# Attention whitening kernel: row and column groups of a chunk's aggregation issued in turn instead of one half after the other

## The chip, the cores and the metric

The kernel runs on one core of a Trainium2 chip. The metric is device time in microseconds (us) of one execution. The profile, the times and the trace come from that one core, so there is no second core to compare with. TensorE is called PE, VectorE DVE, ScalarE ACT, GpSimd POOL and SyncE SP. SP and ACT issue the DMAs; the SP queue is q1 in the profile, the ACT queue is q10.

## The reference

The input `x` has 8 samples of 512 channels on a 96 x 96 grid. Layer 0 is a criss-cross attention, cut here to what matters:

```python
q, k, v = conv1x1(x, wq, bq), conv1x1(x, wk, bk), conv1x1(x, wv, bv)
e_row = einsum('ncyx,ncyi->niyx', q, k)          # along the pixel's row
e_col = einsum('ncyx,ncix->niyx', q, k)          # along its column, own pixel masked
attn  = softmax(concatenate([e_row, e_col], axis=1), axis=1)
a_row, a_col = attn[:, :96], attn[:, 96:]
out = einsum('niyx,ncyi->ncyx', a_row, v) + einsum('niyx,ncix->ncyx', a_col, v)
y = gamma * out + x
```

Layer 1 whitens `y`: the mean and the 16 x 16 covariance of each group of 16 channels over all pixels of all samples, a Cholesky factor, and its inverse applied to every pixel.

## The kernel before, in words

Each of the 8 samples passes through a projection to q and k, energies and exponentials, a projection to v (36 tiles of 256 pixels, each stored to `v_dram` by ACT), and then the **aggregation**, the stage that the change touches. After the last sample a tail solves the whitening and applies it.

The 512 output channels are 4 **chunks** of 128 (`cc`, `KC` = 4). A chunk is aggregated in 24 **groups** (`a`, `2 * NG` = 24). A group takes 8 lines (`R` = 8) of 96 pixels: a **row group** 8 rows of the grid, a **column group** 8 columns. For a group:

- SP loads its part of v from `v_dram` into one of `VS` = 6 slots (`load_v`, L312 to L319; two slots each in the buffers `xt`, `xs` and `vbuf`, in this order). Both kinds carry 384 KB to 96 partitions. A row group is read as 8 pieces of 512 bytes for each partition, a column group as one piece of 4096 bytes.
- PE makes 24 matmuls (`aggregate`, L959 to L971: 8 lines, three terms each) into one of two PSUM places (`agg_lines(a % 2)`).
- DVE scales them and adds them into the accumulator `acc4`, which lies in `qk` (`accumulate`, L773 to L786), and so frees the PSUM place (`pair_free`).

PE waits for its load (`v_loaded`) and for the DVE's work on the group two before. A load waits until PE has read the group six before (`pair_ready`), so loads run up to six groups ahead.

Between the groups of chunk `cc` the kernel finishes chunk `cc - 1`. PE transposes one 512-pixel block after each group from `a` = 1 to 18 (`turn`, L973) and forms its Gram product from `a` = 4 to 21 (`products`, L983); ACT and DVE each evacuate a block (L597, L790). ACT also stores the finished chunk to `y_dram` in 6 pieces of 768 KB (L591), one per three blocks. When a piece is stored, SP loads into its place the residual `x` of the chunk that will use this buffer next (`load_residual`, L321 to L325, 6 pieces of 768 KB for chunks 2 and 3). The table `RES` puts these loads behind the v loads 10, 13, 16, 19, 22 and 25 of the chunk before, counted from that chunk's first load; the last comes behind the second load of the chunk that needs it. ACT adds the bias to each piece in place (L603) and counts it in `biased`. Only then may DVE add to the piece.

The accumulator is stored row by row, so a row group writes within one piece (two groups to a piece), and a column group writes in all six. Before the change chunks 2 and 3 therefore wait piece by piece (L782).

At the start of a sample's aggregation three conditions stand ahead of the loads on SP. The first two loads need the projection's inputs read; the third needs the `xs` buffer free; the fifth and sixth go to `vbuf`, the staging buffer of the v stores, and need all stores of v landed (`v_stored`).

Of the kernel before, what the change touches and what calls it, by code (L numbers as in the profile page):

```python
# [8 lines left out]
def criss_cross_whitening_kernel(nc, x, wq_t, bq, wk_t, bk, wv_t, bv, gamma, out):  # L9
# [9 lines left out]
    N, C, H, W = x.shape  # L19
# [5 lines left out]
    NT = HW // TP  # L25
# [4 lines left out]
    R = 8  # L30
    NG = H // R
# [19 lines left out]
    PAIR_A = PAIR_V + NT  # L51
    PAIR_USES = PAIR_A + KC * 2 * NG
# [11 lines left out]
    V_FIRST = 2  # L64
    SUMS = 2 * NG // (D_STAT - V_FIRST)
    Y_PIECE = 3 * TB
    YP = HW // Y_PIECE
# [4 lines left out]
    BIASED = NT - V_FIRST + (KC - 2) * (HW // (3 * TB))  # L72
# [9 lines left out]
    v_rows = v_dram[:, :, :, :, :].rearrange("n k (y x) h c -> n k x y (h c)", x=W)  # L82
    v_cols = v_dram[:, :, :, :, :].rearrange("n k (y x) h c -> n k y x (h c)", x=W)
# [6 lines left out]
    with ctx:  # L90
# [56 lines left out]
        att_parts = att[0:H, :, :].bitcast(F16).rearrange("p o (l h i) -> p (o l) h i", h=2, i=H)  # L147
# [39 lines left out]
        pair_free = sem("pair_free")  # L187
# [16 lines left out]
        biased = sem("biased")  # L204

        v_stored = [sem(f"v_stored{u}") for u in range(2)]
# [59 lines left out]
        def place(i):  # L266
            if i < KEPT:
                return N - 1, KC - 2 + i // FN, i % FN
            return (i - KEPT) // TPN, (i - KEPT) % TPN // FN, i % FN

        block = ctx.enter_context(nc.Block())

        @block.sync
        def _(sp):
# [9 lines left out]
            with sp.Fori(0, N) as n:  # L284
                def load_x(t, u):
                    sp.dma_start(xt[:, u, :, :], x_px[n, :, :, ds(t * TP, TP)]).then_inc(x_loaded[u], 16)


                for u in range(QS):
                    sp.wait_ge(pair_free, n * PAIR_USES + 2)  # L290
                    sp.dma_start(xq[:, u, :, :], x_px[n, :, :, u * TQ:(u + 1) * TQ]).then_inc(xq_loaded[u], 16)

                for a, b in ((1, 2), (2, NQ // QS)):
                    with sp.Fori(a, b) as j:
                        for u in range(QS):
                            sp.wait_ge(x_seen, n * NQ + j * QS + (u + 1 - QS))
                            sp.wait_ge(qk_ready, n * NQ + j * QS + (u + 1 - QS))
                            sp.dma_start(xq[:, u, :, :], x_px[n, :, :, ds((j * QS + u) * TQ, TQ)]).then_inc(xq_loaded[u], 16)
                    if a == 1:
                        for u in range(V_FIRST):  # L300
                            sp.wait_ge(unit_read, n * UNITS + (SUB * u + SUB))
                            load_x(u, u)

                with sp.Fori(V_FIRST // 2, NT // 2) as j:
                    for u in range(2):
                        sp.wait_ge(unit_read, n * UNITS + j * (2 * SUB) + (SUB * u + SUB))
                        sp.wait_ge(biased, (j * 2 + u) + n * BIASED + 1)
                        load_x(j * 2 + u, u)
                def load_v(a):
                    cc, g = divmod(a, 2 * NG)  # L310
                    if a >= VS:
                        sp.wait_ge(pair_ready, n * PAIR_READY + (READY_A + a - VS + 1))  # L312
                    elif a == 2:
                        sp.wait_ge(unit_read, n * UNITS + (UNITS + 4))
                    elif a == 4:
                        for u in range(2):
                            sp.wait_ge(v_stored[u], n * (8 * NT) + (8 * NT + 16))
                    lines = (v_rows, v_cols)[g // NG][n, cc, :, g % NG * R:(g % NG + 1) * R, :]
                    sp.dma_start(vin[a % VS][0:H, :, :], lines).then_inc(v_loaded[a % VS], 16)  # L319

                def load_residual(cc, p):  # L321
                    sp.wait_ge(bank_ready, n * BANK_USES + (BANK_G + (cc - 2) * NB + p * 3 + 5))
                    sp.wait_ge(y_stored[cc % 2][p], n * (KC // 2 * 16) + 32)
                    sp.dma_start(qk[:, cc % 2, p * Y_PIECE:(p + 1) * Y_PIECE],
                                 x_px[n, :, cc, p * Y_PIECE:(p + 1) * Y_PIECE]).then_inc(acc_loaded[p], 16)  # L325

                sp.wait_ge(xs_lo, n * UNITS + UNITS)
                sp.wait_ge(biased, n * BIASED + (4 + NT - V_FIRST))
                for u in range(2):
                    sp.wait_ge(v_stored[u], n * (8 * NT) + (160 + 16))  # L330
                for a in range(KC * 2 * NG):
                    load_v(a)
                    if a in RES:
                        load_residual(*RES[a])
# [303 lines left out]
        def _(dve):  # L638
# [24 lines left out]
            with dve.Fori(0, N) as n:  # L663
# [71 lines left out]
                for t in range(V_FIRST, D_STAT):  # L735
                    for e in range(SUMS):
                        o, g = divmod((t - V_FIRST) * SUMS + e, NG)
# [34 lines left out]

                def accumulate(cc, a):  # L773
                    cu = cc % 2
                    o, g = divmod(a, NG)
                    if o == 0 and cc < 2:
                        dve.wait_ge(biased, n * BIASED + (4 + NT - V_FIRST))
                    elif o == 0:
                        dve.wait_ge(biased, n * BIASED + (4 + NT - V_FIRST + (cc - 2) * YP + g * YP // NG + 1))
                    elif g == 0:  # L780
                        dve.wait_ge(pair_free, n * PAIR_USES + (PAIR_A + 2 + (2 * cc + 1) * NG))
                    dve.wait_ge(pair_ready, n * PAIR_READY + (READY_A + cc * 2 * NG + a + 1))  # L782
                    l = g * R
                    dst = acc4[:, cu, l:l + R, :] if o == 0 else acc4[:, cu, :, l:l + R]
                    part = agg_lines(a % 2) if o == 0 else agg_lines(a % 2).rearrange("p r y -> p y r")
                    nc.vector.scalar_tensor_tensor(dst, part, v_down, dst, ALU.mult, ALU.add).then_inc(pair_free, 1)  # L786
# [80 lines left out]
        def _(pe):  # L867
# [17 lines left out]
            with pe.Fori(0, N) as n:  # L885
# [36 lines left out]
                for e in range(2 * NG):  # L922
                    o, g = divmod(e, NG)
# [34 lines left out]
                            last.then_inc(bank_ready, 1)  # L958

                def aggregate(cc, a):  # L960
                    v = a % VS
                    if cc == 0 and a == 0:
                        pe.wait_ge(bank_free, n * BANK_USES + (BANK_G + 2))
                    pe.wait_ge(v_loaded[v], n * (KC * 2 * NG // VS * 16) + (cc * (2 * NG // VS) + a // VS + 1) * 16)
                    pe.wait_ge(pair_free, n * PAIR_USES + (PAIR_A + cc * 2 * NG + a + 1))
                    for r in range(R):
                        for i, (vh, ah) in enumerate(((1, 0), (0, 1), (0, 0))):
                            last = nc.tensor.matmul(agg_lines(a % 2)[:, r, :],  # L968
                                                    vin[v][0:H, r, vh * P:(vh + 1) * P],
                                                    att_parts[:, a * R + r, ah, :], start=i == 0, stop=i == 2)  # L970
                    last.then_inc(pair_ready, 1)  # L971

                def turn(cc, b):  # L973
# [49 lines left out]
            for i in range(KEPT):  # L1023
                n, cc, f = place(i)
# [4 lines left out]
            for i in range(KEPT + (N - 1) * TPN, TILES):  # L1029
                n, cc, f = place(i)  # L1030
# [24 lines left out]
```

## Time and profile before

| what | value |
|---|---|
| median of the runs | 5813.54 us (3 runs, 5811.03 to 5815.63) |
| the profiled execution | 5812.15 us |
| its span, first to last instruction | 5810.2 us |
| PE matmul busy | 5041.3 us (87%) |
| DVE busy | 3022.3 us (52%) |
| ACT busy | 2169.4 us (37%) |
| DMA | 1305.38 MB, mean 225 GB/s |
| granted TensorE clock, mean | 0.891 |

Busy time is the union of an engine's instructions. The page also cuts the span in 40 slices; a sample takes a little more than 4 of them, and the last 6 or so are the tail. The DMA share of a stretch is the time of all packets over the time of 16 engines, and it can pass 1, because an engine's packets overlap.

### The profile page before, as it was taken

The page shows a single profiled execution, that of the slowest core. Times are in us where ns is not written, and L with a number is a line of the kernel's source. Part 1 is how long each engine was busy: PE and PEld are TensorE (multiplying, and loading weights), DVE is VectorE, ACT ScalarE, POOL GpSimd, SP SyncE. Part 2 cuts the span into 40 slices and gives each one's busy share as a digit, 9 for nine tenths or more (in the row PEclk, how much of TensorE's full clock was granted, in tenths as well). Part 3 has the DMA queues.
Part 4 walks back from the last instruction along what each step waited for, and adds up shares of the span by engine and source line. Part 5 has one row for each costly group of instructions (what it writes and reads, how often), then busy time and mean ns, then how long its engine had stood idle before and what let it go on. Part 6 is the DMA issues. An engine that isn't in the chain of part 4 may idle for free.

```text
span 5810.2 us, 117765 instructions
## 1 busy us (share of the span) xinstructions
PE 5041.3 (87%) x41538; PEld 4107.3 (71%) x41538; DVE 3022.3 (52%) x3879; ACT 2169.4 (37%) x3311; POOL 1248.0 (21%) x1067
## 2 busy tenths in 40 slices
PE   8997999789987999799988998899978998777777
PEld 6777688777777677778777777767776877733333
DVE  6445663566455643566356644564356635543333
ACT  3442345233533344224523353334422452323333
POOL 1540036002520054003600252004500360000000
PEclk8898979887998889897988799888989798889999
DMA  5369835993589636983599358963698259979999
GB/s 179 120 186 278 262 89 166 266 280 101 165 226 268 202 115 179 281 264 89 160 262 276 118 160 218 286 202 109 180 275 275 82 162 254 270 300 428 428 428 399
DMA packets 843016, 1305.38 MB, mean 225 GB/s; under 512 B 39600, under 2 KB 728272, under 8 KB 810832
## 3 DMA queue, kind: packets, MB, share of 16 engines
q1 hardware_dynamic: 633712, 823.32, 50.8%
q10 hardware_dynamic: 208864, 476.15, 21.9%
q8 instruction: 281, 4.60, 0.4%
q14 instruction: 159, 1.30, 0.1%
HBM read 826.91 MB, written 453.55 MB: 220 GB/s over the span
## 4 chain that ended last, share of the span: by engine, by line
issue 57%; PE 14%; POOL 13%; DMA 11%; POOLq 2%; DVE 1%; SPq 1%; DVEq 0%; ACT 0%; ACTq 0%
DMA att<-y_dram 9%; POOL xs L394 8%; PE pair L933 5%; POOL pbuf L402 5%; PE bank L933 3%; PE bank L1016 2%; PE pair L1016 1%; PE pair L893 1%; PE pair L968 1%; DMA vbuf<-v_dram 1%; DMA xs<-v_dram 1%; DVE att L731 1%; POOLq L402 1%; POOLq L393 1%; PE gram_ps L988 0%
## 5 line engine op out<-in xcount | busy, mean ns | idle before, releaser
L893 PE MATMUL pair<-wv_hi,xs 128*128 128x512 f32 x4608 | 1517.9, 401 | 106.0 <-POOL xs L394 79.0
L394 POOL TENSOR_TENSOR xs<-xt,xs 128x512 fp32r<-128x512 f32 x576 | 769.7, 1344 | 3126.6 <-ACT xs L452 3125.1
L786 DVE SCALAR_TENSOR_TENSOR qk<-pair,cst,qk 128x768 f32<-128x768 f32 x768 | 781.0, 1017 | 739.2 <-PE pair L968 737.5
L893 PEld LDWEIGHTS pair<-wv_hi,xs 128*128 128x128 f32 x4608 | 877.7, 190 | 346.1 <-POOL xs L394 129.5
L667 DVE SCALAR_TENSOR_TENSOR vbuf<-pair,cst,vbuf 128x512 f16<-128x512 f32 x576 | 405.8, 746 | 1029.7 <-ACT vbuf L465 1029.6
L893 PE MATMUL pair<-wv_lo,xs 128*128 128x512 f32 x2304 | 911.4, 396 | 0.0
L452 ACT CAST xs<-xt 128x512 fp32r<-128x512 f32 x576 | 377.1, 656 | 734.9 <-DMA xt<-x 423.1
L597 ACT ACTIVATE ytr<-bank,cst 128x512 f16<-128x512 f32 x384 | 262.9, 687 | 1009.2 <-PE bank L978 510.9
L902 PE MATMUL bank<-att,wqk 128*128 128x384 f32 x1536 | 515.1, 498 | 43.1 <-issue 43.1
L893 PEld LDWEIGHTS pair<-wv_lo,xs 128*128 128x128 f32 x2304 | 439.5, 191 | 82.9
L968 PE MATMUL pair<-att,vbuf 96*128 96x96 f16 x6144 | 346.9, 220 | 151.6 <-DMA vbuf<-v_dram 148.3
L855 DVE TENSOR_SCALAR att<-pair,cst 128x384 f32<-128x384 f32 x384 | 237.1, 617 | 461.9 <-PE pair L1016 419.5
L902 PEld LDWEIGHTS bank<-att,wqk 128*128 128x128 f32 x1536 | 297.1, 195 | 250.9 <-issue 59.6
L968 PE MATMUL pair<-att,xs 96*128 96x96 f16 x6144 | 362.8, 225 | 118.7 <-DMA xs<-v_dram 114.4
L1016 PE MATMUL bank<-att,vbuf 128*128 128x384 f32 x720 | 303.2, 503 | 164.1 <-DMA att<-y_dram 164.1
L968 PEld LDWEIGHTS pair<-att,vbuf 96*128 96x128 f16 x6144 | 314.0, 106 | 170.4 <-issue 150.5
L968 PEld LDWEIGHTS pair<-att,xs 96*128 96x128 f16 x6144 | 330.2, 109 | 143.0 <-issue 113.4
L968 PE MATMUL pair<-att,xt 96*128 96x96 f16 x6144 | 368.9, 228 | 66.3 <-DVE att L675 36.6
L687 DVE TENSOR_REDUCE xmax<-att 128x1536 f32 x192 | 332.1, 1750 | 150.3 <-DMA att<-x 110.8
L623 ACT ACTIVATE att<-bank,cst 128x384 f32<-128x384 f32 x384 | 221.5, 581 | 479.2 <-DMA out<-att 328.4
L968 PEld LDWEIGHTS pair<-att,xt 96*128 96x128 f16 x6144 | 336.0, 111 | 83.6 <-issue 72.4
L933 PE MATMUL pair<-qk 64*96 64x96 f16 x3072 | 382.7, 301 | 10.1 <-DVE vbuf L667 7.3
(140 smaller groups left out, 6801.3 us busy)
## 6 DMA issues: line engine op xcount, KB each, us to landing
att<-x SPq DMA_DIRECT2D x192, 768.0 KB, 5.8
xt<-x SPq DMA_DIRECT2D x288, 512.0 KB, 4.4
v_dram<-vbuf ACTq DMA_DIRECT2D x288, 512.0 KB, 5.1
y_dram<-qk ACTq DMA_DIRECT2D x192, 768.0 KB, 8.2
out<-att ACTq DMA_DIRECT2D x128, 1152.0 KB, 18.6
att<-y_dram SPq DMA_DIRECT2D x120, 1152.0 KB, 17.9
xt<-v_dram SPq DMA_DIRECT2D x256, 384.0 KB, 9.1
xs<-v_dram SPq DMA_DIRECT2D x256, 384.0 KB, 9.2
```

The lines of the kernel that those rows point to most:

```text
L394: pool.tensor_tensor(xs[:, q, 1, :, :], xt[:, u, :, q::SUB], xs[:, q, 0, :, :].bitcast(F32), ALU.subtract).then_inc(xs_lo, 1)
L402: pool.tensor_tensor(pstage[:, v, :, :], att_lines[:, ds(l, RT), :], factor[:, ds(l, RT)].unsqueeze(2).broadcast_to([H, RT, H]), ALU.mult) ...
L452: nc.scalar.copy(xs[:, q, 0, :, :], xt[:, u, :, q::SUB]).then_inc(xs_hi, 1)
L597: nc.scalar.activation(ytr_slots[u][:, :, 0:P], turn_ps[u].rearrange("p (s c) -> p s c", c=P), ACT.Copy, scale=y_up).then_inc(bank_high, 1)
L667: last = nc.vector.scalar_tensor_tensor(vout[:, u, :, q, 1, :], pair[:, u, q, :].rearrange("p (k c) -> p k c", c=P), v_up, vout[:, u, :, q ...
L687: nc.vector.tensor_reduce(xmax[:, ds(j * QS + u, 1)], xq[:, u, :, :], AX.XY, ALU.max, apply_absolute_value=True).then_inc(x_seen, 1)
L786: nc.vector.scalar_tensor_tensor(dst, part, v_down, dst, ALU.mult, ALU.add).then_inc(pair_free, 1)
L893: last = nc.tensor.matmul(pair[:, u, q, :], lhs, rhs, start=i == 0, stop=i == len(terms) - 1)
L902: last = nc.tensor.matmul(bank[:, u % 2, 0:TQ], wqk[:, k, :], xq[:, u, k, :], start=k == 0, stop=k == KC - 1)
L933: last = nc.tensor.matmul(agg_lines((e + 2) % 3)[0:H, r, :], qk_line(q, o, l), qk_line(k, o, l), start=i == 0, stop=i == 2)
L968: last = nc.tensor.matmul(agg_lines(a % 2)[:, r, :], vin[v][0:H, r, vh * P:(vh + 1) * P], att_parts[:, a * R + r, ah, :], start=i == 0, st ...
L1016: nc.tensor.matmul(dst, wmat[:, cc, :], src[:, (2 * b + e) * FB:(2 * b + e + 1) * FB], start=True, stop=True).then_inc(fin_ready[e], 1)
```

## The change

One function, `turn_of`, maps the position `a` of a group within its chunk to its kind `o` (0 row, 1 column) and its number `g`. Before, positions 0 to 11 are the row groups and 12 to 23 the column groups. After, even positions are row groups and odd ones column groups. Loads, matmuls and accumulations all use it. Three waits change with it.

```diff
+        def turn_of(a):
+            return a % 2, a // 2
...
                 def load_v(a):
-                    cc, g = divmod(a, 2 * NG)
+                    cc, o, g = a // (2 * NG), *turn_of(a % (2 * NG))
                     if a >= VS:
                         sp.wait_ge(pair_ready, n * PAIR_READY + (READY_A + a - VS + 1))
+                    if a == 1:
+                        for u in range(2):
+                            sp.wait_ge(v_stored[u], n * (8 * NT) + (8 * NT + 16))
                     elif a == 2:
                         sp.wait_ge(unit_read, n * UNITS + (UNITS + 4))
-                    elif a == 4:
-                        for u in range(2):
-                            sp.wait_ge(v_stored[u], n * (8 * NT) + (8 * NT + 16))
-                    lines = (v_rows, v_cols)[g // NG][n, cc, :, g % NG * R:(g % NG + 1) * R, :]
+                    lines = (v_rows, v_cols)[o][n, cc, :, g * R:(g + 1) * R, :]
...
                 def accumulate(cc, a):
                     cu = cc % 2
-                    o, g = divmod(a, NG)
-                    if o == 0 and cc < 2:
-                        dve.wait_ge(biased, n * BIASED + (4 + NT - V_FIRST))
-                    elif o == 0:
-                        dve.wait_ge(biased, n * BIASED + (4 + NT - V_FIRST + (cc - 2) * YP + g * YP // NG + 1))
-                    elif g == 0:
-                        dve.wait_ge(pair_free, n * PAIR_USES + (PAIR_A + 2 + (2 * cc + 1) * NG))
+                    o, g = turn_of(a)
+                    if a == 0:
+                        dve.wait_ge(biased, n * BIASED + (4 + NT - V_FIRST + max(cc - 1, 0) * YP))
+                    else:
+                        dve.wait_ge(pair_free, n * PAIR_USES + (PAIR_A + 2 + 2 * cc * NG + a))
...
                 def aggregate(cc, a):
+                    o, g = turn_of(a)
...
-                                                    att_parts[:, a * R + r, ah, :], start=i == 0, stop=i == 2)
+                                                    att_parts[:, o * H + g * R + r, ah, :], start=i == 0, stop=i == 2)
```

A column group reads pixels of every row of the grid, so the first one needs every v store landed; the wait moves from position 4 to position 1. Since a column group writes in every piece of the accumulator, the first group of chunks 2 and 3 now waits for all six pieces. And since neighbours in the order now write the same pixels, each accumulation waits for the one before it to be complete.

**The first loads of a sample on SP.** These are SP's rows at the start of the aggregation, before the change; `96x8x256` is a row group's load.

```order
L319 DMA xt<-v_dram 96x8x256
L319 ISA
L319 DMA xt<-v_dram 96x8x256
L314 REGISTER_ALU
L319 ISA [waits unit_read]
L319 DMA xs<-v_dram 96x8x256
L319 ISA
L319 DMA xs<-v_dram 96x8x256
L317 REGISTER_ALU
L319 ISA [waits v_stored1,v_stored0]
L319 DMA vbuf<-v_dram 96x8x256
```

The same place after the change; `96x2048` is a column group's load.

```order
L322 DMA xt<-v_dram 96x8x256
L318 REGISTER_ALU
L322 DMA xt<-v_dram 96x2048 [waits v_stored1,v_stored0]
L320 REGISTER_ALU
L322 ISA [waits unit_read]
L322 DMA xs<-v_dram 96x8x256
L322 ISA
L322 DMA xs<-v_dram 96x2048
L322 ISA
L322 DMA vbuf<-v_dram 96x8x256
```

Four loads stood ahead of the wait for the v stores; now one does.

**The first groups of chunk 2 on DVE.** Before, from the last work on chunk 0's Gram sums on: `L786` is an accumulation, `L790` the low part of a transposed block.

```order
L797 SCALAR_TENSOR_TENSOR gram_sb<-gram_ps,cst,gram_sb 128x256
L779 REGISTER_ALU
L782 REGISTER_ALU [waits biased]
L786 SCALAR_TENSOR_TENSOR qk<-pair,cst,qk 128x768 [waits pair_ready]
L782 REGISTER_ALU [waits biased]
L786 SCALAR_TENSOR_TENSOR qk<-pair,cst,qk 128x768 [waits pair_ready]
L779 REGISTER_ALU
L782 REGISTER_ALU [waits biased]
L786 SCALAR_TENSOR_TENSOR qk<-pair,cst,qk 128x768 [waits pair_ready]
L790 SCALAR_TENSOR_TENSOR ytr<-bank,cst,ytr 128x4x128 [waits bank_high]
```

The same place after the change; `128x96x8` is a column group's accumulation.

```order
L798 SCALAR_TENSOR_TENSOR gram_sb<-gram_ps,cst,gram_sb 128x256
L780 REGISTER_ALU
L783 REGISTER_ALU [waits biased]
L787 SCALAR_TENSOR_TENSOR qk<-pair,cst,qk 128x768 [waits pair_ready]
L782 REGISTER_ALU
L783 REGISTER_ALU [waits pair_free]
L787 SCALAR_TENSOR_TENSOR qk<-pair,cst,qk 128x96x8 [waits pair_ready]
L782 REGISTER_ALU
L783 REGISTER_ALU [waits pair_free]
L787 SCALAR_TENSOR_TENSOR qk<-pair,cst,qk 128x768 [waits pair_ready]
L791 SCALAR_TENSOR_TENSOR ytr<-bank,cst,ytr 128x4x128 [waits bank_high]
```

The first accumulation of the chunk is the only one that waits for `biased`, now with the count of all six pieces, and every later one waits for DVE's own `pair_free`.

## Rows read from the trace of the kernel before

**Rows 1.** Page, the span in 40 slices: what the DMA engines moved

```profile
GB/s 179 120 186 278 262 89 166 266 280 101 165 226 268 202 115 179 281 264 89 160 262 276 118 160 218 286 202 109 180 275 275 82 162 254 270 300 428 428 428 399
```

**Rows 2.** Windows, halves of chunks 0 to 2: length, PE/PEld/DVE/ACT/POOL busy, PEclk, DMA share, GB/s

```profile
403.80:425.30 21.50, 17.89 (x289) 16.83 (x286) 12.19 (x12) 0.00 (x0) 0.00 (x0) 0.76 1.03 225
425.30:441.60 16.30, 13.89 (x281) 12.25 (x281) 12.21 (x12) 0.00 (x0) 0.00 (x0) 1.00 1.08 258
442.20:468.70 26.50, 21.84 (x379) 20.56 (x380) 17.99 (x22) 6.97 (x11) 0.00 (x0) 1.00 1.11 295
468.70:506.60 37.90, 27.90 (x411) 26.00 (x408) 18.16 (x23) 12.85 (x13) 0.00 (x0) 0.81 1.05 286
507.40:538.10 30.70, 24.58 (x367) 23.54 (x365) 18.00 (x22) 8.34 (x11) 0.00 (x0) 0.83 1.08 299
538.10:573.70 35.60, 27.66 (x414) 25.44 (x413) 18.18 (x23) 12.94 (x13) 0.00 (x0) 0.84 1.05 268
```

**Rows 3.** Timeline of SP at the start of sample 0's aggregation (start, length, count)

```profile
393.24 0.92 SPq L319 DMA_DIRECT2D xt<-v_dram  x2
396.58 0.90 SPq L319 DMA_DIRECT2D xs<-v_dram  x2
404.59 0.90 SPq L319 DMA_DIRECT2D vbuf<-v_dram  x2
```

**Rows 4.** DMA issues of 404 to 405 us: size, us to landing

```profile
vbuf<-v_dram SPq DMA_DIRECT2D x1, 384.0 KB, 3.7
```

**Rows 5.** DMA issues of 396 to 400 us: the last two v stores

```profile
v_dram<-vbuf ACTq DMA_DIRECT2D x2, 512.0 KB, 5.2
```

**Rows 6.** Busy time by windows of 2 us within chunk 0

```profile
403.00:405.00 2.00, 2.00 (x29) 2.00 (x27) 1.02 (x1) 0.00 (x0) 0.00 (x0) 0.50 0.25 88
408.00:410.00 2.00, 1.68 (x36) 1.39 (x32) 1.73 (x3) 0.00 (x0) 0.00 (x0) 1.00 1.20 229
418.00:420.00 2.00, 1.75 (x23) 1.76 (x24) 1.02 (x1) 0.00 (x0) 0.00 (x0) 0.50 1.14 253
```

**Rows 7.** Timeline of ACT, start of chunk 3 (last residual piece)

```profile
578.98 1.57 ACT L603 ACTIVATE qk<-qk,cst 128x1536 f32<-128x1536 f32 x1 [7.92 <-DMA qk<-x]
```

**Rows 8.** Timeline of DVE, start of chunk 3

```profile
575.10 1.02 DVE L786 SCALAR_TENSOR_TENSOR qk<-pair,cst,qk 128x768 f32<-128x768 f32 x1 [0.89 <-PE pair L968]
...
582.77 1.02 DVE L786 SCALAR_TENSOR_TENSOR qk<-pair,cst,qk 128x768 f32<-128x768 f32 x1 [4.47 <-PE pair L968]
```

**Rows 9.** Timeline of PE, third group of chunk 3

```profile
580.63 2.10 PE L968 MATMUL pair<-att,xs 96*128 96x96 f16 x24 [2.50 <-DMA xs<-v_dram]
```

**Rows 10.** Timeline of ACT, start of chunk 2

```profile
510.82 1.57 ACT L603 ACTIVATE qk<-qk,cst 128x1536 f32<-128x1536 f32 x1 [7.27 <-DMA qk<-x]
```

**Rows 11.** Timeline of DVE, chunk 2

```profile
507.41 1.02 DVE L786 SCALAR_TENSOR_TENSOR qk<-pair,cst,qk 128x768 f32<-128x768 f32 x1 [0.39 <-PE pair L968]
...
514.02 1.02 DVE L786 SCALAR_TENSOR_TENSOR qk<-pair,cst,qk 128x768 f32<-128x768 f32 x1 [3.67 <-PE pair L968]
...
526.30 1.02 DVE L786 SCALAR_TENSOR_TENSOR qk<-pair,cst,qk 128x768 f32<-128x768 f32 x1 [0.35 <-PE pair L968]
...
528.33 1.02 DVE L786 SCALAR_TENSOR_TENSOR qk<-pair,cst,qk 128x768 f32<-128x768 f32 x1 [0.35 <-PE pair L968]
```

**Rows 12.** Timeline of PE, twelfth group of chunk 2

```profile
534.99 2.10 PE L968 MATMUL pair<-att,vbuf 96*128 96x96 f16 x24 [3.68 <-DMA vbuf<-v_dram]
```

**Rows 13.** Groups of instructions: all accumulations

```profile
L786 DVE SCALAR_TENSOR_TENSOR qk<-pair,cst,qk 128x768 f32<-128x768 f32 x768 | 781.0, 1017 | 739.2 <-PE pair L968 737.5
```

**Rows 14.** Waits in total: us, times, longest

```profile
DVE qk L786 <- PE pair L968: 737.5, 691, 6.7
...
DVE ytr L790 <- ACT ytr L597: 36.9, 88, 1.0
```

**Rows 15.** Timeline of SP, start of chunk 3

```profile
571.59 7.40 SPq L319 DMA_DIRECT2D vbuf<-v_dram  x2
```

**Rows 16.** Busy time by windows, just before the third group of chunk 3

```profile
579.00:581.00 2.00, 0.37 (x5) 0.38 (x6) 0.00 (x0) 2.00 (x2) 0.00 (x0) 0.50 0.67 145
```

## The prediction

> **What bounds the kernel now.** I read the slices of the page first. The GB/s line repeats a pattern eight times, and in each sample two neighbouring slices of 145 us stand highest, in the first at 278 and 262 [rows 1]. By the program this is the aggregation; its chunks 0 to 2 alone last from 403.8 to 573.7 us in sample 0 [rows 2]. The view by windows then shows its halves in sample 0 [rows 2]. The columns to read there are the length, DVE busy and the DMA share. DVE is busy for 18 us of halves that last 26 to 38 us, and PE's time is not full either, so neither is the bound over a whole half. The DMA share is 1.03 to 1.11 in every half. The column halves of chunks 1 and 2, which carry the v loads, the stores of y and the residual loads together, are the longest (37.9 and 35.6 us). So up to the end of chunk 2 the length is that of the transfers. What counts is then when the stream of v loads starts, and whether the DMA engines ever run dry.
>
> In chunk 0 nothing runs but v loads. In a stretch of row loads alone the rate is 229 GB/s, so a row group (384 KB, 0.393 MB) takes 1.72 us [rows 6]. The column half moves 258 GB/s, so a column group takes 1.52 us [rows 2]. The mean is 1.62 us.
>
> **First term, the head start.** SP issues four loads, at 393.24 and 396.58 us and just behind, and then holds until the stores of v have landed. The fifth load goes out at 404.59 [rows 3] and lands 3.7 us later [rows 4]. From 403 to 405 us the DMA engines have almost nothing to do: share 0.25, 88 GB/s [rows 6]. The four early loads are thus a real lead: PE works through them while the engines refill. After the change one load is ahead of the wait and five more come behind it. The second load goes out when the fifth does now. So every group from the fifth on lands three loads later: 3 x 1.62 = 4.9 us for each sample. Can the three missing loads speed up the stores that they ran beside? The last two stores land 5.2 us after issue [rows 5], while the engines are nearly empty from 403 us on, so little of this is queueing; I choose 0.1 us for what comes back, and keep 0.3 for the bound. That is 4.8 us, 8 x 4.8 = 38 us. PE can't make this up, because behind it every half to the end of chunk 2 is at the pace of the transfers [rows 2], and each load waits on the one before in the same queue. The bounds: 3 x 1.52 less 0.3 is 4.3 us, 34 in all. If row loads among column loads cost as much as SP's issue holds suggest (two issues in 3.7 us each, half of the 7.40 of [rows 15]), the three missing loads (two column, one row) cost 2 x 1.52 + 3.7 = 6.7 us, 54 in all.
>
> **Second term, all pieces first.** In chunk 3 the last bias activation starts at 578.98 and takes 1.57 us: the six pieces are ready at 580.55 [rows 7]. The chunk's first accumulation starts at 575.10 now [rows 8]. After the change it stands for 5.45 us, and queued behind it on DVE are the second accumulation, the third and the first transposed block; PE has two PSUM places and may go two groups ahead. But PE is short of a load anyway: its third group starts at 580.63 after idling for DMA [rows 9]. With the change it can start when the first accumulation ends, 580.55 + 1.02 = 581.57, some 0.1 later with the semaphore. The delay is 1.0 us, not 5.45. The load that PE waited for is then long there. In chunk 2 the pieces are ready at 510.82 + 1.57 = 512.39 [rows 10], 4.98 us behind the first accumulation at 507.41, and the third could start at 512.39 + 1.02 for the first and 2.1 for PE's third group at its slow clock [rows 9], 515.5 instead of 514.02 [rows 11]. These 1.5 us or less are swallowed: the twelfth group of that chunk waits 3.68 us for its own load [rows 12], which hangs on the queue and not on PE. In chunk 3 no such gap follows, so I count 1.0 us for each sample, 8 us. The bounds are nothing and the full 5.45 + 4.98 = 10.4 us, 83 in all.
>
> **What I cost at nothing.** Each later accumulation waits for the one before. DVE idles 739 us before the 768 accumulations, and 691 of them are released by PE [rows 13, 14], so the one before has long ended. For the other 77 I bound the wait by that of the low parts on ACT, 36.9 / 88 = 0.42 us [rows 14]: at most 32 us were the cover gone. The matmuls keep their number and shape. The accumulations keep their number, and one of 768 elements takes 1017 ns in the group that holds both kinds [rows 13]. Mixing row and column loads in one queue I cost at nothing too: a window in which row loads give way to column loads moves 253 GB/s, between 229 and 258 [rows 6, 2], so a mixture runs at the mean of its parts. The bounds of this are the two pure rates: if all 96 loads took 1.52, it would give back 48 x 0.20 = 9.6 us a sample, 77 in all; if all took 1.72, the same would be lost.
>
> Here two statements of the Trainium skill can be set beside the rows. "DMA: Bandwidth & Descriptors", section "Anatomy of one DMA", fits a transfer as 2.0 us fixed and the bytes at 436 GB/s. A load would take 0.9 us of streaming by it, and the first term would be estimated at 8 x 3 x 0.9 = 22 us instead of 38. The rows show 1.5 to 1.7 us, so the trace doesn't agree, and the row is used.
>
> The same page, section "Specifications", puts line rate at transfers of 512 bytes and more. By that rule both kinds would cost alike, and their order would not matter. The rows have 229 against 258 GB/s.
>
> **Sum.** 38 + 8 = 46 us. The profiled execution took 5812.15 us (span 5810.2), so it would take 5858; the median of the runs lies 1.4 above it, so 5860 there, 0.8% slower.
>
> **The rivals.** *The full price of the six pieces.* If in chunks 2 and 3 the third load is there when the first accumulation would start, PE stands for the whole 10.4 us, and the time is 5814 + 38 + 83 = 5935. It decides once that load lands some 5 us sooner, for instance because half the loads behind the residual are dearer or cheaper. Against it: the last residual piece stands ahead of this load in the same queue, so they move together.
>
> *The lead is not on the path.* If the groups of chunks 1 and 2 that go at 2.03 us [rows 11] are bound by PE, they could absorb the lateness of chunk 0. What is left is the second term or less: 5814 + 0 to 8, which is no measurable difference. For it: four or five groups in the row halves do run at this pace. Against: the share in these halves is still 1.08 to 1.11 [rows 2], so the transfers lose no time there that could be won back.
>
> *Faster: SP is freed.* A row load has 768 pieces, a column load 96. SP's queue holds only so many, and two issues take 7.40 us at the start of chunk 3 [rows 15]. Before the third group lands there the engines are down to 145 GB/s at a share of 0.67 [rows 16]. With half of the pieces in any six loads, SP might never be held, and loads and residuals would go out earlier. If the row halves of chunks 1 and 2 then ran at 2.03 us a group, 12 x 2.03 = 24.4 us in place of 26.5 and 30.7, this would give back 8.4 us a sample, 67 in all: 5860 - 67 = 5793. It decides at 46 / 8 = 5.8 us a sample. Against: a full queue is no empty engine, and over these halves the share is above 1.
>
> **How the numbers follow.** A measurement of this kernel can tell about 0.2%, 12 us, from no change. The forecast has 0.60, the full price 0.10, the lead off the path 0.10, SP freed 0.13, and 0.07 is for a mixture that is dearer than its parts. Slower is 0.60 + 0.10 + 0.07 = 0.77, same 0.10, faster 0.13. The forecast's own range is 34 + 0 to 54 + 8 x (1.0 + 1.5) = 74, that is 5848 to 5888. The range for 8 in 10 goes down to 5805, which takes in the lead off the path and part of SP freed, and up to 5905, short of the full price.
>
> **What the profile after would show.** The first term: the second load issued at the v stores' landing, PE idle some 4 us behind its first group, and chunk 0 longer by about 5 us from its first accumulation to its last. The second: the first accumulation of chunks 2 and 3 released by ACT's bias, 5 us late, with the third only 1 us late. Against SP freed: issues of 0.3 us everywhere would show the release, and unchanged lengths of chunks 1 and 2 that it brings nothing. I am wrong if chunks 1 to 3 change by more than a few us, since I hold their transfers to be the same work in another order.

## The result, and the profile after

| | median | runs | profiled execution, span |
|---|---|---|---|
| before | 5813.54 us | 5, 5810.45 to 5826.13 | 5812.15, 5810.2 |
| after | 5846.79 us | 5, 5839.07 to 5857.33 | 5846.79, 5845.0 |

The changed kernel is slower: ratio 1.0062, interval 1.0051 to 1.0073, that is 36 us (30 to 42). The forecast was 5860 with a range from 5805 to 5905.

Times below are ratios to runs of the kernel before on the same chip, turned to us with 5813.5. Those runs had medians of 5802.6, 5817.4 and 5811.7 in the three sessions, so ratios can be compared, medians can't. The figures in brackets are 95% intervals.

**The start of a sample's aggregation.** The timeline of SP after, sample 0 (start, length, count), answers to [rows 3]:

```profile
393.90 9.16 SPq L322 DMA_DIRECT2D xt<-v_dram  x2
403.31 0.92 SPq L322 DMA_DIRECT2D xs<-v_dram  x2
404.41 0.89 SPq L322 DMA_DIRECT2D vbuf<-v_dram  x2
405.58 3.54 SPq L322 DMA_DIRECT2D xt<-v_dram  x2
```

The first row merges the one early load with the second, which ends the row at 403.06 and so was issued some 0.3 us before that, at 402.7. The first accumulation starts at 404.30, so this load goes out 1.6 us ahead of it. The fifth load of before went out 0.8 us behind the first accumulation, which starts at 403.79. Against that common mark the second load now goes out 2.4 us sooner than the fifth did. The DMA issues of 396 to 400.5 us show why; compare [rows 5].

```profile
v_dram<-vbuf ACTq DMA_DIRECT2D x2, 512.0 KB, 2.9
```

The last two stores of v land 2.9 us after issue, not 5.2. It is the same in all eight samples: 2.9 us after, 4.7 to 5.4 before, with the stores issued at the same distance from the first accumulation. The prediction had looked for queueing in the window from 403 us on, when it was over. The windows that tell are those before it. Kernel before (columns as in [rows 2]):

```profile
399.00:401.00 2.00, 0.00 (x0) 0.00 (x0) 0.61 (x3) 0.86 (x2) 0.00 (x0) 0.84 1.10 363
401.00:403.00 2.00, 1.35 (x18) 1.36 (x19) 0.43 (x2) 0.00 (x0) 0.00 (x0) 0.50 1.13 340
```

And after:

```profile
400.00:402.00 2.00, 0.00 (x0) 0.00 (x0) 1.03 (x3) 0.86 (x2) 0.00 (x0) 0.65 0.71 241
402.00:404.00 2.00, 1.84 (x24) 1.85 (x24) 0.00 (x0) 0.00 (x0) 0.00 (x0) 0.50 0.33 54
408.00:410.00 2.00, 2.00 (x28) 2.00 (x27) 1.02 (x1) 0.00 (x0) 0.00 (x0) 0.50 1.13 250
```

Before, the stores shared full engines with the early loads; after, they have them nearly alone. The timeline of PE after shows the hole that is left, 2.27 us where the prediction has some 4:

```profile
402.16 2.10 PE L970 MATMUL pair<-att,xt 96*128 96x96 f16 x24 [4.57 <-DVE att L678]
406.53 2.10 PE L970 MATMUL pair<-att,xt 96*128 96x96 f16 x24 [2.27 <-DMA xt<-v_dram]
```

**The start of chunk 3.** ACT, DVE and PE of sample 0 after, which answer to [rows 7 to 9]:

```profile
583.85 1.57 ACT L606 ACTIVATE qk<-qk,cst 128x1536 f32<-128x1536 f32 x1 [8.29 <-DMA qk<-x]
```

```profile
585.54 2.16 DVE L787 SCALAR_TENSOR_TENSOR qk<-pair,cst,qk 128x768 f32<-128x768 f32 x2 [5.98 <-ACT qk L606]
588.76 1.02 DVE L787 SCALAR_TENSOR_TENSOR qk<-pair,cst,qk 128x768 f32<-128x768 f32 x1 [1.05 <-PE pair L970]
```

```profile
586.62 2.10 PE L970 MATMUL pair<-att,xs 96*128 96x96 f16 x24 [4.35 <-DVE qk L787]
```

The first accumulation is now released by ACT's last bias, and PE's third group by that accumulation: 585.54 + 1.02 = 586.56, and it starts at 586.62. Before, the same group waited for its load.

**By halves.** Windows of sample 0 after, each from the end of the group before to the end of its twelfth or twenty-fourth group: chunk 0, chunk 1 and chunk 2, two rows each.

```profile
404.30:427.10 22.80, 17.65 (x281) 16.69 (x282) 12.21 (x12) 0.00 (x0) 0.00 (x0) 0.72 1.11 261
427.10:443.60 16.50, 14.16 (x287) 12.72 (x285) 12.21 (x12) 0.00 (x0) 0.00 (x0) 0.98 1.12 258
443.60:469.00 25.40, 22.25 (x389) 20.77 (x386) 17.96 (x23) 6.89 (x11) 0.00 (x0) 1.00 1.08 311
469.00:510.40 41.40, 28.78 (x412) 26.75 (x413) 18.10 (x23) 12.90 (x13) 0.00 (x0) 0.79 1.08 265
510.40:539.70 29.30, 25.70 (x391) 24.84 (x389) 18.77 (x25) 8.44 (x12) 0.00 (x0) 0.84 1.03 285
539.70:579.10 39.40, 28.17 (x409) 25.96 (x406) 18.13 (x23) 12.83 (x13) 0.00 (x0) 0.81 1.08 275
```

Against [rows 2] the second half of chunk 1 has grown from 37.9 to 41.4 us and its rate has fallen from 286 to 265 GB/s. It now holds row loads beside stores and residual loads. Chunk 0 is 39.3 us long here against 37.8, so 1.5 us longer and not the 5 that the prediction gives as a sign.

One sample scatters by 1 to 3 us, so lengths are better read over all eight. The view by windows sums them: eight windows, each from the end of one chunk's last accumulation to the end of the next one's. The sums follow for chunk 0 (from its first accumulation), 1, 2 and 3, first those of before, then those of after.

```profile
sum 310.02, PE 261.67 PEld 243.12 DVE 195.27 ACT 0.00 POOL 0.00; mean PE 32.71 PEld 30.39 DVE 24.41 ACT 0.00 POOL 0.00
...
sum 515.52, PE 406.09 PEld 377.16 DVE 288.77 ACT 158.52 POOL 0.00; mean PE 50.76 PEld 47.15 DVE 36.10 ACT 19.82 POOL 0.00
...
sum 558.37, PE 428.81 PEld 401.66 DVE 293.79 ACT 170.21 POOL 0.00; mean PE 53.60 PEld 50.21 DVE 36.72 ACT 21.28 POOL 0.00
...
sum 407.49, PE 375.48 PEld 358.97 DVE 293.15 ACT 110.73 POOL 0.00; mean PE 46.93 PEld 44.87 DVE 36.64 ACT 13.84 POOL 0.00
```

```profile
sum 323.60, PE 250.62 PEld 230.13 DVE 195.41 ACT 0.00 POOL 0.00; mean PE 31.33 PEld 28.77 DVE 24.43 ACT 0.00 POOL 0.00
...
sum 531.15, PE 404.43 PEld 374.22 DVE 288.75 ACT 158.41 POOL 0.00; mean PE 50.55 PEld 46.78 DVE 36.09 ACT 19.80 POOL 0.00
...
sum 547.33, PE 422.09 PEld 396.70 DVE 294.06 ACT 170.12 POOL 0.00; mean PE 52.76 PEld 49.59 DVE 36.76 ACT 21.26 POOL 0.00
...
sum 414.01, PE 375.77 PEld 362.12 DVE 293.45 ACT 110.63 POOL 0.00; mean PE 46.97 PEld 45.27 DVE 36.68 ACT 13.83 POOL 0.00
```

That is +13.6, +15.6, -11.0 and +6.5 us, 24.7 in all. The remaining 10 us of the 34.8 between the two spans lie outside the aggregation, in code that is the same in both. Over all fourteen profiled kernels the time outside it runs from 4016 to 4029 us (4019 before, 4029 after), so this is scatter.

How far a chunk scatters can be read in the kernel before and in those of the experiments below that keep the chunk's order and its wait for the pieces. The sums then run from 302.4 to 310.7 us in chunk 0, from 507.3 to 516.5 in chunk 1, from 550.0 to 559.5 in chunk 2 and from 399.7 to 408.3 in chunk 3 (six to eight profiles each, with full residual loads). By these bands chunk 0 and chunk 1 of the changed kernel stand clear above, chunk 3 stands above by 5.7 us, and chunk 2 is 2.7 us below. So the profiles give the shape of the loss, and the timed ratios its size.

### The profile page after: what moved, and what is told of

Same layout as the page of the kernel before. It is cut to its first block, busy times and chain, and to the rows that moved or that the text cites. A ratio compares the mean times of both kernels' runs of the same rounds, so it can differ in the third digit from the quotient of the medians.

```text
span 5845.0 us, 118389 instructions
## 1 busy us (share of the span) xinstructions
PE 5023.2 (86%) x41538; PEld 4088.9 (70%) x41538; DVE 3021.0 (52%) x3879; ACT 2168.1 (37%) x3311; POOL 1246.3 (21%) x1067
## 4 chain that ended last, share of the span: by engine, by line
issue 58%; PE 14%; POOL 13%; DMA 11%; POOLq 2%; DVE 1%; SPq 0%; ACT 0%; DVEq 0%; ACTq 0%
DMA att<-y_dram 9%; POOL xs L397 8%; PE pair L934 5%; POOL pbuf L405 5%; PE bank L934 3%; PE bank L1018 2%; PE pair L1018 1%; PE pair L894 1%; PE pair L970 1%; DMA xt<-v_dram 1%; DVE att L734 1%; POOLq L405 1%; DMA qk<-x 1%; POOLq L396 1%; PE gram_ps L990 0%
## 5 line engine op out<-in xcount | busy, mean ns | idle before, releaser
L970 PE MATMUL pair<-att,xs 96*128 96x96 f16 x6144 | 374.7, 229 | 167.7 <-DMA xs<-v_dram 106.4
L970 PE MATMUL pair<-att,xt 96*128 96x96 f16 x6144 | 354.4, 223 | 96.5 <-DMA xt<-v_dram 54.1
L970 PE MATMUL pair<-att,vbuf 96*128 96x96 f16 x6144 | 331.2, 215 | 121.9 <-DMA vbuf<-v_dram 111.8
L970 PEld LDWEIGHTS pair<-att,xt 96*128 96x128 f16 x6144 | 321.3, 108 | 116.7 <-issue 91.5
L970 PEld LDWEIGHTS pair<-att,vbuf 96*128 96x128 f16 x6144 | 299.6, 103 | 139.8 <-issue 122.5
```

What stands on the lines that cost most here:

```text
L970: last = nc.tensor.matmul(agg_lines(a % 2)[:, r, :], vin[v][0:H, r, vh * P:(vh + 1) * P], att_parts[:, o * H + g * R + r, ah, :], start=i ...
```

## The experiments

"Chunk n alternates" means that the order and the waits of the change are used in that chunk alone. A tuple `ALT` names the chunks that alternate (`HYB` and `MIXED` serve the last experiment):

```python
def turn_of(cc, a):
    if cc in HYB:
        return MIXED[a]
    return (a % 2, a // 2) if cc in ALT else divmod(a, NG)
```

Where chunk 1 gets another order, or runs with small residual loads, a table `ORDERS` lists the order of its groups instead:

```python
def turn_of(cc, a):
    return ORDERS[cc][a] if cc in ORDERS else divmod(a, NG)
```

In all of them the changed chunk also has the wait of each accumulation for the one before it.

**The wait for the v stores alone.**

```diff
+                    if a == 1:
+                        for u in range(2):
+                            sp.wait_ge(v_stored[u], n * (8 * NT) + (8 * NT + 16))
                     elif a == 2:
                         sp.wait_ge(unit_read, n * UNITS + (UNITS + 4))
-                    elif a == 4:
-                        for u in range(2):
-                            sp.wait_ge(v_stored[u], n * (8 * NT) + (8 * NT + 16))
```

> Order of the groups as before; only the wait for the v stores moves from the fifth load to the second. In the profile after the change the last v stores landed 2.9 us after issue and not 5.2, so the second load went out 2.2 us earlier than the fifth did. Theory 1 (head start less the relief of the stores): three row loads of 1.72 us less 2.2 us is 3 us a sample, 22 to 25 us in all, and the last two v stores again land in 2.9 us. Theory 2 (the term as the prediction sized it, with no relief): 38 us. Theory 3 (the lead was never on the path): within 6 us of the kernel before.

Measured: 1.0048 (1.0031 to 1.0065), 28 us (18 to 38). The stores again land in 2.9 us, by the DMA issues of the same stretch, and chunk 0 sums to:

```profile
sum 335.33, PE 263.08 PEld 244.62 DVE 195.34 ACT 0.00 POOL 0.00; mean PE 32.88 PEld 30.58 DVE 24.42 ACT 0.00 POOL 0.00
```

335.33 - 310.02 = 25.3 us. The head start is a term of its own, and the relief of the stores is part of it. Without that relief it would have been 38, at the very end of the interval. That the lead is off the path is refuted.

**All pieces first.**

```diff
-                        dve.wait_ge(biased, n * BIASED + (4 + NT - V_FIRST + (cc - 2) * YP + g * YP // NG + 1))
+                        dve.wait_ge(biased, n * BIASED + (4 + NT - V_FIRST + (cc - 1) * YP))
```

> Order as before; only the row groups of chunks 2 and 3 wait for all six residual pieces instead of piece by piece. Theory 1: the first accumulation of both chunks starts 5 us later, but the third, which waits for its load, only about 1 us, and chunk 2 takes that back: 0 to 8 us slower. Rival (full price of the pieces): 10 us a sample, 80 us slower.

Measured: 1.0014 (1.0004 to 1.0025), 8 us (2 to 15). The waits in total show how little of a wait reaches the end:

```profile
DVE qk L786 <- PE pair L968: 638.4, 664, 6.2
...
DVE qk L786 <- ACT qk L603: 101.6, 16, 7.6
```

DVE stands 101.6 us in 16 waits for ACT, and almost all of it is taken from its waits for PE, which fall from the 737.5 us of [rows 14] by 99.1. The full price is refuted. The profile also puts the cost where the prediction does. Chunk 3 sums to 416.07 us, 8.6 above before and above the band of 399.7 to 408.3, and chunk 2 with 559.1 stays within its own:

```profile
sum 416.07, PE 374.91 PEld 359.51 DVE 292.36 ACT 110.63 POOL 0.00; mean PE 46.86 PEld 44.94 DVE 36.55 ACT 13.83 POOL 0.00
```

**Chunk 0 alternates, the others don't.**

```diff
+        ALT, HYB = (0,), ()
```

> Only chunk 0 alternates (with the wait for the v stores at its second load); chunks 1 to 3 are as before. Theory 1: chunk 0 ends 1.7 us later in the changed kernel's profile than in that of before, so 8 x 1.7 = 14 us, at most the 22 us of the head start. Rival (mixing in the queue is itself dearer or cheaper): the difference to the run with the wait alone leaves the band of -10 to +5 us.

Measured: 1.0033 (1.0021 to 1.0045), 19 us (12 to 26). Chunk 0:

```profile
sum 329.26, PE 258.38 PEld 238.30 DVE 195.35 ACT 0.00 POOL 0.00; mean PE 32.30 PEld 29.79 DVE 24.42 ACT 0.00 POOL 0.00
```

It is 6 us less than with the wait alone, and the changed kernel's chunk 0 is 12 less. By time the difference is 9 us less, with overlapping intervals. So a mixed queue is not dearer in chunk 0, where nothing but v loads runs, and perhaps a little cheaper.

**Chunks 1 to 3 alternate, chunk 0 doesn't.**

```diff
+        ALT, HYB = (1, 2, 3), ()
```

> Chunks 1 to 3 alternate, chunk 0 is as before with its four early loads. Between the two profiles chunk 1 grew by 2.0 us a sample, chunk 2 shrank by 1.4, chunk 3 grew by 0.8. Theory 1 (head start is most of the cost): 8 x 1.4 = 11 us slower. Rival (the order itself is what costs): 25 us or more. Rival (a mixed queue is cheaper and only the head start hid it): 0 or faster.

Measured: 1.0032 (1.0019 to 1.0045), 19 us (11 to 26), more than I expected; the interval reaches both the 11 us and the 25 of the rival. The two parts add up to the whole: 19 + 19 = 38, against 36. About half of the loss is therefore not in the start of a sample. Eight of this half are the wait for the pieces; some 11 are left, with an interval of about 1 to 20.

**Chunk 1 alone alternates.**

```diff
+        ALT, HYB = (1,), ()
```

> Only chunk 1 alternates; chunk 0 keeps its four early loads, chunks 2 and 3 are as before. When chunks 1 to 3 alternated, chunk 1 took 66.4 us against 64.4: its first half 1.8 us shorter, its second 3.8 longer. Theory A (the dear row loads move from the half that has only stores beside them, and that PE paces at 2.0 us a group, into the half that also carries the residual loads, which the transfers pace): chunk 1 again 2.0 us longer, 16 us in all. Rival B (chunk 1 is longer because chunks 2 and 3 or the late start of the chunk after change it): chunk 1 within 0.5 us of 64.4 and the time within 5 us of before.

Measured: 1.0011 (1.0001 to 1.0021), 6 us (1 to 12). Chunk 1:

```profile
sum 528.80, PE 409.51 PEld 379.75 DVE 288.80 ACT 158.52 POOL 0.00; mean PE 51.19 PEld 47.47 DVE 36.10 ACT 19.81 POOL 0.00
```

The profile gives 13.3 us more than before, just beyond what the runs allow. But chunk 1 is longer in all four profiled kernels with full residual loads in which it alternates: 528.8 to 531.5 us for the eight samples, against 507.3 to 516.5 in the eight in which it doesn't. So the sign holds. Part of it may come back behind: chunk 2 of this kernel, in its old order, sums to 551.4 us, 7.0 less than before, though within its band.

**Chunk 1, columns first.**

```diff
+        ORDERS = {1: [(1 - a // NG, a % NG) for a in range(2 * NG)]}
```

> Only chunk 1 is changed: its twelve column groups come first and its twelve row groups last, so nothing is mixed in the queue, but every dear row load now lies in the half with the residual loads. Theory A (where the row loads lie counts): worse than alternating, chunk 1 some 4 us longer than 64.4, about 30 us in all. Rival C (mixing the two kinds in one queue is what costs): chunk 1 within 1 us of 64.4 and no difference in time.

Measured: 0.9978 (0.9966 to 0.9990), 13 us faster than before (6 to 20). Chunk 1:

```profile
sum 507.99, PE 405.30 PEld 376.67 DVE 288.88 ACT 158.52 POOL 0.00; mean PE 50.66 PEld 47.08 DVE 36.11 ACT 19.82 POOL 0.00
```

My theory fell here. All dear row loads lie beside the residual loads, and the chunk is 7.5 us shorter in sum, not 30 longer. It is not the place of the row loads that makes an alternating chunk 1 longer. Of the versions that compute the whole this is the fastest. But 507.99 us is no less than the 507.3 of a kernel with rows first (the one with the added wait of the accumulations, below), and that wait is in this run too. So the runs don't show whether the gain comes from the order at all.

**Chunk 1, alternating first half, unmixed second half.**

```diff
+        ORDERS = {1: [(a % 2, a // 2) for a in range(NG)] + [(0, g) for g in range(NG // 2, NG)] + [(1, g) for g in range(NG // 2, NG)]}
```

> Only chunk 1 is changed. Its first twelve groups alternate; the second twelve are six row groups and then six column groups. So each half holds the same six row and six column loads as when the chunk alternates, but the half with the residual loads is not mixed group by group. Chunk 1 took 64.4 us rows first, 63.5 columns first, 66.1 to 66.4 alternating. Theory C (mixing beside the residual loads is what costs): 64 to 64.7 us, no slower than before. Theory A' (which half holds how many rows counts): 66 us, 0.1 to 0.3% slower like the chunk that alternates.

Measured: 1.0009 (1.0000 to 1.0018), 5 us (0 to 10). Chunk 1:

```profile
sum 515.49, PE 402.04 PEld 373.04 DVE 288.65 ACT 158.51 POOL 0.00; mean PE 50.25 PEld 46.63 DVE 36.08 ACT 19.81 POOL 0.00
```

By the profile the chunk is as long as before, which speaks for mixing in its second half as the cost. The view by windows of the halves says where. The first half sums to 225.6 us with twelve row groups (before) and to 194.1 with none (columns first); with six of them it takes 210.5 here and 209.7 to 214.5 in the four alternating kernels, which is close to 209.9, the mean of the two pure halves. The second halves follow, of before (no row groups), of columns first (twelve), of this run (six, unmixed) and of the run in which chunk 1 alone alternates (six, mixed):

```profile
sum 289.88, PE 215.69 PEld 199.27 DVE 145.09 ACT 103.40 POOL 0.00; mean PE 26.96 PEld 24.91 DVE 18.14 ACT 12.92 POOL 0.00
sum 313.85, PE 227.94 PEld 208.97 DVE 145.16 ACT 103.29 POOL 0.00; mean PE 28.49 PEld 26.12 DVE 18.14 ACT 12.91 POOL 0.00
sum 305.01, PE 219.74 PEld 201.80 DVE 145.05 ACT 103.33 POOL 0.00; mean PE 27.47 PEld 25.23 DVE 18.13 ACT 12.92 POOL 0.00
sum 314.87, PE 224.89 PEld 206.65 DVE 145.16 ACT 103.42 POOL 0.00; mean PE 28.11 PEld 25.83 DVE 18.14 ACT 12.93 POOL 0.00
```

The mean of the pure halves is 301.9. Unmixed the half takes 3 us more, mixed 13 (up to 20 in the other three alternating kernels). The half without row groups scatters from 284.4 to 295.8 in six profiles, which moves the mean by 3 us at most. By time the two versions can't be told apart (5 and 6 us), so the profiles alone carry this.

**Small residual loads, without and with an alternating chunk 1.** In both, part of the residual is left out of chunks 2 and 3.

```diff
-                    sp.dma_start(qk[:, cc % 2, p * Y_PIECE:(p + 1) * Y_PIECE],
-                                 x_px[n, :, cc, p * Y_PIECE:(p + 1) * Y_PIECE]).then_inc(acc_loaded[p], 16)
+                    sp.dma_start(qk[:, cc % 2, p * Y_PIECE:p * Y_PIECE + 128],
+                                 x_px[n, :, cc, p * Y_PIECE:p * Y_PIECE + 128]).then_inc(acc_loaded[p], 16)
```

> Order as before; the residual loads carry 128 of a piece's 1536 columns, so that part of the residual is left out, with every wait in place. It is the partner of the next run. Chunks 1 and 2 move 4.7 MB less each; at the 335 GB/s or so of such stretches that is 8 to 14 us a chunk: 5590 to 5690 us.

> The same small residual loads (that part of the residual is left out), with chunk 1 alternating. Theory C with the residual loads as partner (a row load mixed with them is what is dear): chunk 1 as long as in the run before it, within 0.5 us. Rival (mixing costs beside the stores of y or alone): again 1.5 to 2 us longer, 12 to 16 us in time.

Measured: 0.9445 (0.9431 to 0.9459) and 0.9461 (0.9449 to 0.9473). The gain of 323 us is far more than I expected from their bytes (4.3 MB in each of the two chunks rather than the 4.7 above, since a twelfth of each load stays). Chunk 1 of the first and then of the second:

```profile
sum 400.06, PE 357.70 PEld 336.33 DVE 288.35 ACT 160.59 POOL 0.00; mean PE 44.71 PEld 42.04 DVE 36.04 ACT 20.07 POOL 0.00
```

```profile
sum 403.84, PE 357.17 PEld 335.50 DVE 288.68 ACT 161.04 POOL 0.00; mean PE 44.65 PEld 41.94 DVE 36.08 ACT 20.13 POOL 0.00
```

The chunk grows by 3.8 us in sum when it alternates, against 13.3 with full residual loads. By the profiles this points to the residual loads as partner. The times do not: the ratios differ by 0.0016, 9 us, with overlapping intervals, which is no less than the 6 us (1 to 12) with full residual loads. It stays undecided.

**Chunk 2 alone alternates.**

```diff
+        ALT, HYB = (2,), ()
```

> Only chunk 2 alternates. When chunks 1 to 3 did, chunk 2 took 68.0 us against 69.8. Theory A (its first half loses the long wait before the twelfth group, its second half pays for the row loads, and the two differ by what chunk 1 left in the queue): 1 to 2 us shorter a sample, 8 to 14 us faster than before, if chunk 1 as before leaves it the same start. Rival (the gain was only the other face of the longer chunk 1): no difference, or slower by the wait for the pieces, 8 us.

Measured: 1.0015 (1.0002 to 1.0027), 9 us slower (1 to 16). The chunk sums to:

```profile
sum 560.66, PE 432.27 PEld 404.41 DVE 294.12 ACT 170.12 POOL 0.00; mean PE 54.03 PEld 50.55 DVE 36.77 ACT 21.26 POOL 0.00
```

The 11 us that chunk 2 seemed to win in the changed kernel are not there. They stand in one more profile, that of the kernel whose chunks 1 to 3 alternate, but not in that of the last experiment, whose chunks 1 to 3 are the same:

```profile
sum 544.20, PE 420.52 PEld 394.88 DVE 293.98 ACT 170.22 POOL 0.00; mean PE 52.57 PEld 49.36 DVE 36.75 ACT 21.28 POOL 0.00
sum 562.26, PE 423.47 PEld 397.75 DVE 293.97 ACT 170.09 POOL 0.00; mean PE 52.93 PEld 49.72 DVE 36.75 ACT 21.26 POOL 0.00
```

An alternating chunk 2 thus scatters from 544.2 to 562.3 us, around the 550.0 to 559.5 of the old order. Whether a longer chunk 1 ahead of it shortens it is not shown. Nor does mixing show as a cost here, although this chunk too carries stores and residual loads.

**The wait for the accumulation before, alone.**

```diff
+                    if a > 0:
+                        dve.wait_ge(pair_free, n * PAIR_USES + (PAIR_A + 2 + 2 * cc * NG + a))
...
-                    elif g == 0:
-                        dve.wait_ge(pair_free, n * PAIR_USES + (PAIR_A + 2 + (2 * cc + 1) * NG))
```

> Order as before; only the wait of each accumulation for the one before it is added. The prediction costs it at nothing, since DVE mostly waits for PE: within 6 us of before. Rival (the wait is exposed where accumulations run back to back): 0.42 us on the 77 that PE does not release, up to 32 us.

Measured: 0.9986 (0.9976 to 0.9996), 8 us less (2 to 14). In this order of the groups it costs nothing, as predicted. No run tests it alone in the alternating order. I have no mechanism for a gain.

**All chunks alternate, with the four early loads back.** Chunk 0 begins with row groups 0 to 3 and the wait for the v stores is at its fifth load again. Column groups 0 to 7 and row groups 4 to 11 then alternate, and column groups 8 to 11 end it.

```diff
+        ALT, HYB = (1, 2, 3), (0,)
+        MIXED = ([(0, g) for g in range(4)] + [(o, g + (4 if o == 0 else 0)) for g in range(NG - 4) for o in (1, 0)]
+                 + [(1, g) for g in range(NG - 4, NG)])
```

> All chunks alternate, but chunk 0 begins with four row groups, so the four early loads are back ahead of the wait for the v stores. Theory 1 (the head start is a term of its own, additive): the whole 19 us of chunk 0 is given back, and since the profiles show a mixed queue in chunk 0 at 253 GB/s against 222 and 246, perhaps a few us more: 10 to 20 us slower than before instead of 36. Rival (alternating in chunk 0 costs too): 25 us or more.

Measured: 1.0033 (1.0020 to 1.0047), 19 us (12 to 27). It is level with the kernel whose chunks 1 to 3 alternate (1.0032). Chunk 0 sums to 298.60 us, below the 310.02 of before and 4 us below the band of unchanged chunks 0:

```profile
sum 298.60, PE 248.10 PEld 228.27 DVE 195.35 ACT 0.00 POOL 0.00; mean PE 31.01 PEld 28.53 DVE 24.42 ACT 0.00 POOL 0.00
```

So alternating costs chunk 0 nothing that shows; what it loses in the change is the head start.

## Why the forecast held, and where its terms were off

The direction, the mechanism of the start and the order of size held; the sum was 46 us and the measured loss is 36 (30 to 42). That it came so near is in part luck: the term of the head start was some 19 us too high in the change itself, and a term put at nothing was worth some 11.

1. *The aggregation goes at the pace of the transfers, and a late start is not made up.* Shown for the late start: moving one wait costs 28 us, and 25 of them stand in chunk 0.
2. *The head start, 38 us.* Mis-sized. That so little of the stores' 5.2 us was queueing was wrong: without the loads beside it a v store lands 2.3 us sooner, and 0.1 was allowed for it. Three loads less this are 8 x (4.9 - 2.3) = 21 us; 28 (18 to 38) were measured. In the change itself the share of chunk 0 is 19 (12 to 26). Two signs missed with it: PE is idle for 2.3 us behind its first group, not some 4, and chunk 0 is longer by 13.6 / 8 = 1.7 us, not about 5.
3. *All pieces first, 8 us, not 83.* Shown: 8 us (2 to 15), and by the profile in chunk 3, as predicted. PE's third group started at the end of the first accumulation, to within 0.1 us.
4. *Own waits of DVE at nothing.* Shown in the old order, 8 us below nothing if anything; in the alternating order they were not tested alone.
5. *Mixing at nothing.* This step missed. The window in chunk 0 from which I took it holds v loads alone, with one passage from row to column loads, and in chunk 0 it is right or on the good side. In chunk 1, beside stores and residual loads, it did not hold: chunks 1 to 3 cost 19 us, some 11 (1 to 20) more than the pieces. The profiles put 13 to 16 us into chunk 1, all of it in the second half, and none that can be told from scatter into chunk 2; the timed run of chunk 1 alone gives 6 (1 to 12). Both bounds given, 77 us either way, hold. The prediction called itself wrong if chunks 1 to 3 changed by more than a few us. In the profiles they grow by 11 us in sum, 1.4 for each sample, and chunk 1 alone by 2.0 for each. Errors 2 and 5 had opposite signs, so the sum came out nearer than its terms.
6. *SP freed.* It did not come about as a gain: chunks 1 to 3 together got longer, not shorter. At the start of chunk 3 SP is still held, as the timeline after shows, which answers to [rows 15]:

```profile
573.79 4.69 SPq L322 DMA_DIRECT2D vbuf<-v_dram  x2
580.23 4.31 SPq L322 DMA_DIRECT2D xt<-v_dram  x2
```

Two issues still take 4.3 to 4.7 us there, down from 7.40.

The section "Anatomy of one DMA" of "DMA: Bandwidth & Descriptors" in the Trainium skill says that the fixed part of a transfer is "dominated by completion latency": its semaphore moves only when the last byte is confirmed in the target memory. The section, with the fit that the prediction sets beside its rows, describes DMAs issued from GpSimd; the loads and stores here go out on SP and ACT. The trace doesn't agree for the v store. The first of the last two is issued at 397.16 us, its packets run from 398.0 to 399.7, and it lands 2.9 us after issue: 0.9 us pass ahead of the first packet and some 0.35 behind the last, 1.3 us in all. The other 2.3 us of the 5.2 before were the loads beside it.

What stays open is why mixed row and column loads are dearer in the second half of chunk 1 and not visibly so in chunk 2, and why the kernel with columns first in chunk 1 is faster. For the first there are the longer chunk 1 in four profiles and its size in the timed run of that chunk alone, 1 to 12 us. The wait of each accumulation for the one before it is in all of these runs and was not taken out of them, so it is not excluded as a part of it; the unmixed second half has this wait too and takes 10 us less. That the residual loads are the partner is what two profiles suggest and the timings don't bear out.

## What to carry to other kernels

Before moving a wait ahead of loads, count the loads that lose their lead, and then read the window in which they ran: what shared the engines with them will now be done sooner, and that comes back off the price. A wait on an engine costs only what it adds past the wait that already ends last there, here 1 us out of 5. A price for mixing transfers holds only for the company in which it was read.

## What the runs showed of the hardware

- A 512 KB store of v lands in 5.2 us with 384 KB loads in flight beside it and in 2.9 without, although it was issued at the same point. Of the 2.9 us, its packets take 1.7.
- With the residual loads cut to a twelfth the kernel is 323 us faster, 323 / 96 = 3.4 us for each load of 768 KB. At the 229 to 258 GB/s of chunk 0 the bytes left out would take 2.8 to 3.1 us by themselves, so on balance nothing of them was hidden. Two other things are part of the 323 us: the waits for the last pieces at the starts of chunks 2 and 3, and a higher granted clock of TensorE (mean 0.922 against 0.891).
- Profiled executions of kernels that share the code of a chunk differ by some 8 to 10 us in its sum over eight samples, about 1 us a sample, and by up to 13 us outside the aggregation. That is the size of the effects here.
